# A mixture-of-experts stage on eight cores: the gate moved ahead of the product, the product kept in PSUM

## The chip, the cores and the metric

The kernel runs as one program on the eight cores of one Trainium2 chip; each core computes 16 of the 128 batches, 1024 tokens of 128 features, with no exchange between cores. The metric is the device time of one execution in microseconds (us), that of the slowest core. A core has the engines PE (matmul), DVE (VectorE), ACT (ScalarE), POOL (GpSimd) and SP (which here only issues DMAs). Each runs its own list of instructions in order; semaphores order them against each other.

## The reference

```python
x = x + tanh(g_xattn) * xattn(layernorm(x), ctx, ctx, mask, wq, bq, wk, bk, wv, bv)   # 16 heads of 8
x = x + tanh(g_ffn) * ffn(layernorm(x), gate_w, expert_bias, w1, w2, w3, sw1, sw2, sw3)

def ffn(x):
    logits = x @ gate_w.T
    sel = top_k(logits + expert_bias, 4)
    g = softmax over the four selected logits, 0 for the other experts     # [tokens, 16]
    routed = sum over e of g[:, e:e+1] * ((silu(x @ w1[e].T) * (x @ w3[e].T)) @ w2[e].T)
    return routed + (silu(x @ sw1.T) * (x @ sw3.T)) @ sw2.T
```

All matrices of an expert are 128 x 128. Every expert is computed for every token; the gate g weights it, and is 0 for most. A batch is 64 tokens, and attention stays inside a batch.

## The kernel before, in words

**Halves and steps.** The 1024 tokens are four quarters of 256. Attention runs by quarters; the expert stage runs by two halves (CHUNKS) of 512 tokens. In each half there are 17 *steps*, 16 experts and the shared one, and the text numbers them f = 0 to 33. Step 0 is the shared expert of the first half, steps 1 to 16 its experts 0 to 15; steps 17 to 32 are experts 0 to 15 of the second half, step 33 its shared expert. Attention of the second half runs in between the first steps of the first half.

**One step.** PE makes two products of 128 x 512, *up1* (w1) and *up3* (w3), each as three float16 matmuls of rounded parts and remainders (L485 to L487). ACT computes silu of up1 into `silu` (L736). DVE multiplies it with up3, read from PSUM, into `hid` (L984). POOL multiplies `hid` with the gate, `gate_b`, into `gated_hid` (L1074). The down product on PE then takes `gated_hid`. For steps 0 to 8 and 33 this is one float32 matmul (*plain*, L471). For steps 9 to 32 (`split`) ACT rounds `gated_hid` into `gated_h` (L748), DVE computes the remainder `gated_l` (L993), and PE makes three matmuls of the faster rounded type (L466 to L468). w2 is split in the same way beforehand, in four pieces (`w2_split`, L742 and L989); down 9 waits for all four.

**PSUM banks.** up1 and up3 take banks in turn from a ring: three banks in the first half, four in the second (H_RINGS). A bank of up1 is free when silu has read it, a bank of up3 when DVE's product has (`up`, `take`).

**Gates.** The router of a half (DVE, parts 0 to 7, `router`) gives the gates; PE transposes them (`gateT`), ACT copies them out of PSUM (L724). Experts 0 to 7 of the first half are spread over the partitions by PE and ACT (`spread`, L613 and L731). All others go by SP: written to DRAM (`gate_scr`, L421) and loaded back as a broadcast into `gate_b` in groups of two to four experts (L433). For the first half, these loads wait until POOL has finished the remainders of w1 and w3 (`w_rest`, four pieces, L1051), since their staging area lies in `gate_b`; for the second half a group waits until the first half's gating of these experts is done.

**Order.** One list, ORDER, written out in the file, gives the order of the work on all engines: every engine walks through it and takes what is its part of each entry. In the kernel before an entry has parts on several engines at once: `("up3", f)` is PE's up3, DVE's product and POOL's gating; `("up1", f)` is PE's up1 and ACT's silu; `("split", f)` is ACT's rounding and DVE's remainder; `("st", n)` is PE's scores, ACT's exponentials (L698, L700) and POOL's remainder of them (L1057).

Of the kernel before, what the change touches and what calls it, by code (L numbers as in the profile page):

```python
# [54 lines left out]
SPLIT = 9  # L55
ROUNDED = 4
# [12 lines left out]
    ("ln1_stats", 0), ("ln1_stats", 1), ("ln1_scale", 0), ("mask", 0), ("xT", 0), ("ln1_stats", 2),  # L69
    ("k_fast", 0), ("ln1_scale", 1), ("ln1_scale", 2), ("q_fast", 0), ("v", 0), ("v", 1), ("xT", 1),  # L70
    ("diag", 0), ("xT", 2), ("bias_v", 0), ("scores", 0), ("v_sum", 0), ("scores", 1), ("v_sum", 1),
    ("v_split", 0), ("max", 0), ("q_slow", 1), ("scores", 2), ("max", 1), ("scores", 3), ("q_rest", 1),
    ("k_slow", 1), ("max", 2), ("q_slow", 2), ("max", 3), ("k_rest", 1), ("neg", 0), ("maxT", 0), ("v", 2),
    ("q_rest", 2), ("v_sum", 2), ("k_slow", 2), ("q_stack", 1), ("v_split", 1), ("v_split", 2), ("k_stack", 1),
    ("k_rest", 2), ("diag", 1), ("q_stack", 2), ("k_stack", 2), ("router", 0, 6), ("max", 4), ("max", 5),
    ("ones", 0), ("w_rest", 0), ("st", 0), ("st", 1), ("st", 2), ("st", 3), ("scores", 4), ("scores", 5),
    ("w_high", 0), ("scores", 6), ("w_high", 1), ("scores", 7), ("max", 6), ("max", 7), ("diag", 2),
    ("neg", 1), ("maxT", 1), ("pv", 0), ("pv", 1), ("scores", 8), ("w_rest", 1), ("pv", 2), ("w_high", 2),
    ("max", 8), ("scores", 9), ("scores", 10), ("w_high", 3), ("w2_load", 0), ("st", 4), ("st", 5), ("st", 6),
    ("st", 7), ("norm", 0), ("max", 9), ("max", 10), ("scores", 11), ("pv", 3), ("max", 11), ("pv", 4),  # L80
    ("pv", 5), ("norm", 1), ("diag", 3), ("norm", 2), ("pv", 6), ("neg", 2), ("pv", 7), ("scores", 12),
    ("norm", 3), ("ln2_stats", 0), ("ln2_stats", 1), ("maxT", 2), ("scores", 13), ("max", 12), ("scores", 14),
    ("max", 13), ("ln2_scale", 0), ("gate_terms", 0), ("scores", 15), ("w_rest", 2), ("max", 14),
# [1051 lines left out]
```

## Time and profile before

| | us |
|---|---|
| median of 3 runs (lowest to highest) | 158.9 (158.01 to 159.03) |
| profiled execution | 158.8 |
| span of its slowest core, core 6 | 157.0 |
| spans of the eight cores | 153.2 to 157.0 |
| busy in the span: PE, DVE, ACT, POOL | 119.0, 114.8, 93.1, 92.8 |

The profile is of the slowest core. The span runs from its first to its last instruction. Times in rows are from the span's start. A busy time includes the latency of an instruction, and instructions of one engine overlap a little, on PE more than elsewhere; the pitch from one start to the next tells what one costs when they follow each other.

### The profile page before, as it was taken

To read this page: it belongs to the slowest core of one execution; us is meant where nothing else is said; L and a number is where in the kernel's file an instruction comes from. 1 tells how busy PE (TensorE), PEld (TensorE's weight loads), DVE (VectorE), ACT (ScalarE), POOL (GpSimd) and SP (SyncE) were. 2 spreads that over 40 slices of the span, in tenths; PEclk is the share of its full clock that TensorE was granted. 3 is DMA by queue.
4 is the path that set the end of the run, shared out by engine and by line. 5 is a ranking of instruction groups with operands and counts; after the bars stand their busy time and mean duration, and the time that the engine had idled before them with its cause. 6 is when DMAs were issued, how large, how long until landed. Compare 5 with 4: busy or idle time off the path is not lost.

```text
span 157.0 us, 2628 instructions; the slowest of 8 cores (153.2 to 157.0 us)
## 1 busy us (share of the span) xinstructions
PE 119.0 (76%) x795; PEld 66.8 (43%) x795; DVE 114.8 (73%) x282; ACT 93.1 (59%) x170; POOL 92.8 (59%) x92
## 2 busy tenths in 40 slices
PE   5219839815186434986999999799899999899892
PEld 1016625504063433444554544344454455455461
DVE  0347996447852999754595499869998988799952
ACT  3005632499879954789998373396466255676511
POOL 8922002074995856408999884493658597557700
PEclk9955985895555555598799999999999999999999
DMA  4882741356305300000000399927999999000004
GB/s 108 181 264 109 218 156 33 112 159 141 64 6 162 126 3 1 4 6 0 13 2 0 49 128 144 165 61 94 106 92 194 174 154 257 2 2 0 4 0 134
DMA packets 10623, 14.25 MB, mean 91 GB/s; under 512 B 1098, under 2 KB 6218, under 8 KB 10482
## 3 DMA queue, kind: packets, MB, share of 16 engines
q1 hardware_dynamic: 10058, 13.27, 41.4%
q10 hardware_dynamic: 552, 0.82, 1.7%
q8 instruction: 7, 0.11, 0.3%
q14 instruction: 6, 0.05, 0.1%
HBM read 12.64 MB, written 1.38 MB: 89 GB/s over the span
## 4 chain that ended last, share of the span: by engine, by line
PE 40%; DVE 24%; ACT 12%; DMA 8%; issue 8%; SPq 4%; POOL 1%; ACTq 1%; DVEq 0%; POOLq 0%
PE bank L485 7%; DVE gated_l L993 6%; PE bank L486 6%; PE bank L487 6%; DMA x_s<-in_x 5%; DVE hid L984 4%; DMA q_stack<-q_scr 3%; PE bank L471 3%; ACT q_diag L686 3%; SPq L408 2%; PE bank L466 2%; PE bank L501 2%; DVE row_max L935 2%; ACT probs_h L700 2%; PE bank L467 2%
## 5 line engine op out<-in xcount | busy, mean ns | idle before, releaser
L1074 POOL TENSOR_TENSOR gated_hid<-hid,gate_b 128x512 f32<-128x512 f32 x32 | 44.4, 1407 | 19.9 <-DVE hid L984 15.7
L736 ACT ACTIVATE silu<-bank 128x512 f32<-128x512 f32 x34 | 20.1, 597 | 19.6 <-PE bank L487 11.6
L993 DVE TENSOR_TENSOR gated_l<-gated_hid,gated_h 128x512 fp32r<-128x512 f32 x24 | 28.5, 1233 | 0.8 <-ACT gated_h L748 0.6
L485 PE MATMUL bank<-x_h,w_h 128*128 128x512 f16 x68 | 26.6, 392 | 1.6 <-DVE hid L984 1.5
L486 PE MATMUL bank<-x_h,w_l 128*128 128x512 f16 x68 | 26.5, 390 | 0.0
L487 PE MATMUL bank<-x_l,w_h 128*128 128x512 f16 x68 | 26.3, 386 | 0.0
L984 DVE TENSOR_TENSOR hid<-silu,bank 128x512 f32<-128x512 f32 x32 | 21.0, 681 | 4.3 <-POOL gated_hid L1074 1.7
L1057 POOL TENSOR_TENSOR probs_l<-probs,probs_h 128x512 f16<-128x512 f32 x16 | 18.1, 1155 | 9.5 <-ACT probs_h L700 9.4
L748 ACT ACTIVATE gated_h<-gated_hid 128x512 fp32r<-128x512 f32 x24 | 14.2, 625 | 6.1 <-POOL gated_hid L1074 3.4
L562 PE MATMUL bank<-q_diag,k_stack 100*64 100x256 f16 x64 | 7.4, 348 | 10.1 <-ACT probs_h L700 6.9
L1044 POOL TENSOR_TENSOR v_l<-v_s,v_h 64x256 f16<-64x256 f32 (+1 forms) x6 | 5.0, 839 | 16.1 <-ACT v_h L655 15.8
L935 DVE TENSOR_REDUCE row_max<-bank 128x8 f32<-128x512 f32 x16 | 10.4, 685 | 5.5 <-PE bank L545 5.5
L545 PE MATMUL bank<-k_stack,q_diag 98*128 98x64 f16 x128 | 8.7, 234 | 7.3 <-DVE q_diag L909 3.3
L466 PE MATMUL bank<-gated_h,w_h 128*128 128x512 f32 x24 | 12.3, 511 | 1.7 <-DVE gated_l L993 1.4
L485 PEld LDWEIGHTS bank<-x_h,w_h 128*128 128x128 f16 x68 | 6.7, 98 | 13.9 <-issue 9.8
L698 ACT ACTIVATE probs<-bank 128x512 f32<-128x512 f32 x16 | 9.8, 613 | 2.4 <-PE bank L562 2.4
L545 PEld LDWEIGHTS bank<-k_stack,q_diag 98*128 98x128 f16 x128 | 7.0, 123 | 9.5 <-DVE q_diag L909 3.8
L1051 POOL TENSOR_TENSOR w_l<-gate_b,w_h 128x640 f16<-128x640 f32 (+2 forms) x8 | 9.6, 1216 | 2.0 <-ACT w_h L669 2.0
L487 PEld LDWEIGHTS bank<-x_l,w_h 128*128 128x128 f16 x68 | 6.8, 100 | 8.5 <-issue 0.8
L700 ACT ACTIVATE probs_h<-bank 128x512 f16<-128x512 f32 x16 | 9.9, 618 | 0.2 <-PE bank L583 0.2
L471 PE MATMUL bank<-gated_hid,w_s 128*128 128x512 f32 x20 | 10.0, 597 | 0.0
L562 PEld LDWEIGHTS bank<-q_diag,k_stack 100*64 100x64 f16 x64 | 3.5, 130 | 14.1 <-issue 11.7
...
## 6 DMA issues: line engine op xcount, KB each, us to landing
gate_b<-gate_scr SPq DMA_DIRECT2D x4, 1024.0 KB, 18.1
gate_b<-gate_scr SPq DMA_DIRECT2D x2, 768.0 KB, 16.6
...
gate_b<-gate_scr SPq DMA_DIRECT2D x1, 512.0 KB, 7.2
...
```

The source lines that it names most:

```text
L466: pe.matmul(dst, w2_h[:, w, :], hi[:, :], start=(s == 0), stop=False)
L471: pe.matmul(bank[Y[c]][:, 0:CH], w2_s[:, w, :], gated_hid[f % GATED][:, :], start=(s == 0), stop=(s == STEPS - 1)).then_inc(w2_mm, 1)
L485: pe.matmul(dst[:, :], hi[:, w, :], x2_h[:, at], start=True, stop=False)
L486: pe.matmul(dst[:, :], lo[:, w, :], x2_h[:, at], start=False, stop=False)
L487: pe.matmul(dst[:, :], hi[:, w, :], x2_l[:, at], start=False, stop=True).then_inc(done, 1)
L545: last = pe.matmul(dst[:, at:at + SEQ], q_diag[0:SROWS, n % (2 * QB), g, 2 * jp:2 * jp + 2, :], k_stack[0:SROWS, g, n * SEQ:(n + 1) * SEQ] ...
L736: act.activation(silu[n % 2][:, :], bank[h_bank(n, 0)][:, :], ACT.Silu).then_inc(f_silu, 1)
L748: act.activation(gated_h[n % ROUNDED][:, :], gated_hid[n % GATED][:, :], ACT.Copy).then_inc(u_hi, 1)
L984: dve.tensor_tensor(dst[:, :], silu[n % 2][:, :], bank[h_bank(n, 1)][:, :], ALU.mult).then_inc(f_hid, 1)
L993: dve.tensor_tensor(gated_l[n % ROUNDED][:, :], gated_hid[n % GATED][:, :], gated_h[n % ROUNDED][:, :].bitcast(F32), ALU.subtract).then_in ...
L1057: pool.tensor_tensor(prob_l[n % RING][:, :], prob[n % RING][:, :], prob_h[n % RING][:, :], ALU.subtract).then_inc(p_lo, 1)
L1074: pool.tensor_tensor(gated_hid[n % GATED][:, :], hid[n % 2][:, :], gate_b[:, e, :], ALU.mult).then_inc(f_gated, 1)
```

## The change

1. **Gate first.** POOL multiplies the gate onto silu's output, into a new buffer `silu_g` (three of them); `hid` is gone. DVE multiplies `silu_g` with up3 from PSUM. So DVE's product comes behind POOL, where POOL came behind DVE.
2. **Product in PSUM.** For split steps DVE writes the product into the bank of up3, in place. ACT's rounding and DVE's remainder read it there. That bank is free when the remainder is done. Plain steps write to `gated_hid` in SBUF as before.
3. **Split steps** are 9 to 30 now; 31 and 32 are plain.
4. **Ring** of the second half: six banks; the first half keeps three.
5. **Order.** Each engine's part has an entry of its own now (`silu`, `gating`, `hid`, `round`, `remain`, `exp`, `p_rest`, `x1`, `v_high`, `v_rest`, `q_high`, `k_high`, `max_out`, `x2_high`, `gate_out`, `spread_out`), and the list is rewritten. Within one engine most of the sequence stays.

The parts of the new order that the text speaks of, by engine:

```
DVE:  ... | max 11 | norm 2 | neg 2 | norm 3 | ln2_stats 0 | ln2_stats 1 | max 12 | max 13 | max 14 | max 15 | x2_rest 0 | ...
DVE:  ... | norm 6 | ln2_stats 2 | hid 1 | norm 7 | hid 2 | hid 3 | hid 4 | ln2_stats 3 | x2_rest 2 | hid 5 | x2_rest 3 | hid 6
      | w2_split 0 | router 1.0 | hid 7 | router 1.1 | w2_split 1 | router 1.2 | hid 8 | router 1.3 | w2_split 2 | hid 9
      | router 1.4 | remain 9 | router 1.5 | hid 10 | router 1.6 | w2_split 3 | remain 10 | router 1.7 | hid 11 | remain 11 | ...
      | hid 17 | remain 17 | hid 18 | hid 19 | remain 18 | hid 20 | remain 19 | ...
POOL: ... | p_rest 13 | x1 5 | p_rest 14 | p_rest 15 | gating 1 | x1 6 | gating 2 | ln2_stats 2 | x1 7 | gating 3 | gating 4
      | w_rest 3 | ln2_stats 3 | gating 5 | gating 6 | ...
ACT:  ... | max_out 0 | w_high 1 | k_high 2 | w_high 2 | exp 0 | exp 1 | exp 2 | v_high 2 | exp 3 | diag 2 | max_out 1 | ...
      | silu 10 | round 9 | gexp 1 | w2_split 3 | silu 11 | round 10 | silu 12 | round 11 | gate_out 1 | round 12 | ...
PE:   ... | up1 10 | down 5 | up3 10 | down 6 | down 8 | up1 11 | up3 11 | down 9 | up1 12 | up3 12 | down 10 | gateT 1 | ...
      | down 17 | up3 20 | down 18 | up3 21 | up1 24 | down 19 | up1 25 | up3 22 | up1 26 | up3 23 | down 20 | out 0 | ...
```

The code, without the list and without renamed entries:

```diff
+PLAIN_LAST = 2
+GATING = 3
...
-        silu, hid = ([sb(f"{n}{i}", [128, CH]) for i in range(2)] for n in ("silu", "hid"))
+        silu = [sb(f"silu{i}", [128, CH]) for i in range(2)]
+        silu_g = [sb(f"silu_g{i}", [128, CH]) for i in range(GATING)]
...
-        H_RINGS = ((0, 1, 2), (0, 1, 2, 4))
+        H_RINGS = ((0, 1, 2), (0, 1, 2, 4, 6, 7))
...
-            return SPLIT <= f < LAST
+            return SPLIT <= f < LAST - PLAIN_LAST
...
+        def bank_released(f):
+
+            return (u_lo, f - SPLIT + 1) if split(f) else (f_gated, f + 1)
...
-                            sp.wait_ge(f_gated, EXPERTS * (n - 1) + group.stop)
+                            sp.wait_ge(f_sgate, EXPERTS * (n - 1) + group.stop)
...
-                    dst, hi, lo, done = take(h_bank(f, 1), f_hid, f + 1), w3_h, w3_l, h3_mm
+                    dst, hi, lo, done = take(h_bank(f, 1), *bank_released(f)), w3_h, w3_l, h3_mm
...
-                if step == "up1":
+                if step == "silu":
                     act.wait_ge(h1_mm, n + 1)
 
-                    after(act, f_hid, n - 1)
+                    if n >= 2:
+                        if expert(n - 2) >= 0:
+                            act.wait_ge(f_sgate, routed(n - 1))
+                        else:
+                            act.wait_ge(f_gated, n - 1)
...
-                if step == "split":
-
-                    gated_ready(act, n)
+                if step == "round":
+
+                    act.wait_ge(f_gated, n + 1)
                     after(act, w2_mm, n - ROUNDED + 1 if split(n - ROUNDED) else 0)
                     act.wait_ge(pv_mm, 2 * TILES)
-                    act.activation(gated_h[n % ROUNDED][:, :], gated_hid[n % GATED][:, :], ACT.Copy).then_inc(u_hi, 1)
+                    act.activation(gated_h[n % ROUNDED][:, :], bank[h_bank(n, 1)][:, :], ACT.Copy).then_inc(u_hi, 1)
...
-                if step == "up3":
+                if step == "hid":
                     dve.wait_ge(h3_mm, n + 1)
-                    dve.wait_ge(f_silu, n + 1)
                     if expert(n) < 0:
+                        dve.wait_ge(f_silu, n + 1)
+                        src = silu[n % 2]
+                    else:
+                        dve.wait_ge(f_sgate, routed(n + 1))
+                        src = silu_g[n % GATING]
+                    if split(n):
+                        dst = bank[h_bank(n, 1)]
+                    else:
 
                         after(dve, w2_mm, n - GATED + 1)
                         dst = gated_hid[n % GATED]
-                    else:
-                        after(dve, f_gated, gated(n - 1))
-                        dst = hid[n % 2]
-                    dve.tensor_tensor(dst[:, :], silu[n % 2][:, :], bank[h_bank(n, 1)][:, :], ALU.mult).then_inc(f_hid, 1)
+                    dve.tensor_tensor(dst[:, :], src[:, :], bank[h_bank(n, 1)][:, :], ALU.mult).then_inc(f_gated, 1)
...
-                    dve.tensor_tensor(gated_l[n % ROUNDED][:, :], gated_hid[n % GATED][:, :],
+                    dve.tensor_tensor(gated_l[n % ROUNDED][:, :], bank[h_bank(n, 1)][:, :],
                                       gated_h[n % ROUNDED][:, :].bitcast(F32), ALU.subtract).then_inc(u_lo, 1)
...
-                    pool.wait_ge(f_hid, n + 1)
-
-                    after(pool, w2_mm, n - GATED + 1)
-                    pool.tensor_tensor(gated_hid[n % GATED][:, :], hid[n % 2][:, :], gate_b[:, e, :], ALU.mult).then_inc(f_gated, 1)
+                    pool.wait_ge(f_silu, n + 1)
+
+                    after(pool, f_gated, n - GATING + 1)
+                    pool.tensor_tensor(silu_g[n % GATING][:, :], silu[n % 2][:, :], gate_b[:, e, :], ALU.mult).then_inc(f_sgate, 1)
```

## Rows read from the trace of the kernel before

**Rows 1.** The page's busy times, and the sum of busy times in stretches, 75 to 157 us.

```profile
PE 119.0 (76%) x795; PEld 66.8 (43%) x795; DVE 114.8 (73%) x282; ACT 93.1 (59%) x170; POOL 92.8 (59%) x92
...
sum 82.00, PE 75.41 PEld 38.74 DVE 66.31 ACT 46.43 POOL 53.23; mean PE 4.71 PEld 2.42 DVE 4.14 ACT 2.90 POOL 3.33
```

**Rows 2.** Groups by line, 105 to 157 us: busy us, mean ns | idle before, releasers.

```profile
L1074 POOL TENSOR_TENSOR gated_hid<-hid,gate_b 128x512 f32<-128x512 f32 x20 | 29.4, 1489 | 14.4 <-DVE hid L984 11.9 <-issue 2.0 <-DMA gate_b<-gate_scr 0.5
L993 DVE TENSOR_TENSOR gated_l<-gated_hid,gated_h 128x512 fp32r<-128x512 f32 x23 | 27.8, 1256 | 0.6 <-ACT gated_h L748 0.6
...
L748 ACT ACTIVATE gated_h<-gated_hid 128x512 fp32r<-128x512 f32 x23 | 13.6, 625 | 5.4 <-POOL gated_hid L1074 2.7 <-PE bank L468 1.4 <-issue 1.2
L984 DVE TENSOR_TENSOR hid<-silu,bank 128x512 f32<-128x512 f32 x19 | 12.4, 678 | 2.3 <-POOL gated_hid L1074 1.7 <-PE bank L487 0.6
...
L736 ACT ACTIVATE silu<-bank 128x512 f32<-128x512 f32 x20 | 11.8, 597 | 13.6 <-DVE hid L984 7.5 <-PE bank L487 6.0
```

**Rows 3.** Order of time on PE: start us, busy us, line; end of the expert stage last.

```profile
127.81 0.38 PE L485 MATMUL bank<-x_h,w_h 128*128 128x512 f16 x1
...
128.45 0.38 PE L485 MATMUL bank<-x_h,w_h 128*128 128x512 f16 x1
...
150.05 0.39 PE L466 MATMUL bank<-gated_h,w_h 128*128 128x512 f32 x1
...
150.73 0.39 PE L466 MATMUL bank<-gated_h,w_h 128*128 128x512 f32 x1
...
151.42 1.02 PE L471 MATMUL bank<-gated_hid,w_s 128*128 128x512 f32 x2
152.28 0.60 PE L629 MATMUL bank<-pack_a_s,v_s 128*128 128x128 f32 x4
```

**Rows 4.** Order of time on PE, waits in brackets with what ended them.

```profile
101.12 0.38 PE L485 MATMUL bank<-x_h,w_h 128*128 128x512 f16 x1 [0.88 <-DVE hid L984]
...
149.28 0.47 PE L466 MATMUL bank<-gated_h,w_h 128*128 128x512 f32 x1 [0.76 <-DVE gated_l L993]
```

**Rows 5.** Order of time on POOL: last weight remainder, gates of steps 9 and 19.

```profile
84.78 2.27 POOL L1051 TENSOR_TENSOR w_l<-gate_b,w_h 128x512 f16<-128x512 f32 x2
...
97.72 1.27 POOL L1074 TENSOR_TENSOR gated_hid<-hid,gate_b 128x512 f32<-128x512 f32 x1 [0.90 <-DMA gate_b<-gate_scr]
...
120.29 2.96 POOL L1074 TENSOR_TENSOR gated_hid<-hid,gate_b 128x512 f32<-128x512 f32 x2 [0.48 <-DMA gate_b<-gate_scr]
```

**Rows 6.** SP's issues in time, then DMA issues: KB each, us to landing.

```profile
100.88 0.33 SPq L421 DMA_DIRECT2D gate_scr<-xnT  x1
104.85 10.48 SPq L433 DMA_DIRECT2D gate_b<-gate_scr  x5
...
gate_b<-gate_scr SPq DMA_DIRECT2D x1, 1024.0 KB, 10.5
...
gate_b<-gate_scr SPq DMA_DIRECT2D x1, 768.0 KB, 15.0
gate_b<-gate_scr SPq DMA_DIRECT2D x1, 512.0 KB, 7.2
```

**Rows 7.** Order of time on DVE: a remainder while POOL has nothing to do.

```profile
99.68 0.69 DVE L993 TENSOR_TENSOR gated_l<-gated_hid,gated_h 128x512 fp32r<-128x512 f32 x1
```

**Rows 8.** Order of time on DVE, PE and POOL around the second half's first scores.

```profile
59.11 1.13 DVE L924 TENSOR_SCALAR gate_hl<-pack_b_s 128x16 f16<-128x16 f32 x1
...
62.94 1.06 PE L562 MATMUL bank<-q_diag,k_stack 100*64 100x256 f16 x8 [2.11 <-DVE row_max L935]
...
71.42 4.52 POOL L1057 TENSOR_TENSOR probs_l<-probs,probs_h 128x512 f16<-128x512 f32 x4 [4.35 <-ACT probs_h L700]
```

**Rows 9.** Order of time on DVE and ACT: router part 6, copy of the gates.

```profile
95.93 0.97 DVE L836 TENSOR_TENSOR masked<-shifted,gexp 128x64 f32<-128x64 f32 x1
...
100.27 0.59 ACT L724 ACTIVATE xnT<-bank 16x512 f32<-16x512 f32 x1 [0.62 <-PE bank L607]
```

More of the change, by code:

```diff
@@ L68 @@
 ORDER = [
[L69 to L83, printed above, removed]
@@ new lines @@
+    ("x1", 0), ("w_rest", 1), ("k_stack", 2), ("w_high", 2), ("router", 0, 6), ("exp", 0), ("exp", 1), ("st", 1),
+    ("st", 2), ("exp", 2), ("scores", 4), ("scores", 5), ("st", 3), ("max", 4), ("p_rest", 3), ("pv", 0),
+    ("scores", 6), ("pv", 1), ("v_high", 2), ("max", 5), ("scores", 7), ("max", 6), ("exp", 3), ("max", 7),
+    ("diag", 2), ("norm", 0), ("w_rest", 2), ("neg", 1), ("maxT", 1), ("gate_terms", 0), ("max_out", 1),
+    ("w2_load", 0), ("pv", 2), ("st", 4), ("w_high", 3), ("exp", 4), ("st", 5), ("max", 8), ("p_rest", 4), ("pv", 3),
@@ new lines @@
+    ("up3", 0), ("norm", 4), ("up3", 1), ("st", 12), ("p_rest", 11), ("router", 0, 7), ("exp", 12), ("gateT", 0),
+    ("st", 13), ("p_rest", 12), ("exp", 13), ("exp", 14), ("pv", 10), ("st", 14), ("p_rest", 13), ("gate_out", 0),
+    ("pv", 11), ("norm", 5), ("exp", 15), ("up1", 2), ("spread_out", 0), ("st", 15), ("x1", 5), ("p_rest", 14),
+    ("pv", 12), ("spread", 0), ("p_rest", 15), ("down", 0), ("spread_out", 1), ("norm", 6), ("spread", 1),
+    ("pv", 13), ("silu", 2), ("spread", 2), ("gating", 1), ("x1", 6), ("gating", 2), ("pv", 14), ("ln2_stats", 2),
@@ new lines @@
+    ("down", 6), ("w2_split", 2), ("hid", 9), ("router", 1, 4), ("remain", 9), ("down", 8), ("silu", 10),
+    ("up1", 11), ("round", 9), ("up3", 11), ("router", 1, 5), ("gating", 10), ("hid", 10), ("gexp", 1),
+    ("router", 1, 6), ("w2_split", 3), ("down", 9), ("remain", 10), ("gating", 11), ("up1", 12), ("silu", 11),
+    ("router", 1, 7), ("round", 10), ("hid", 11), ("up3", 12), ("down", 10), ("remain", 11), ("silu", 12),
+    ("gateT", 1), ("round", 11), ("up1", 13), ("gating", 12), ("up3", 13), ("gate_out", 1), ("hid", 12),
@@ L112 @@
+    ("down", 27), ("up3", 32), ("round", 30), ("down", 28), ("down", 29), ("gating", 32), ("hid", 32), ("down", 30),
+    ("up3", 33), ("hid", 33), ("down", 31), ("down", 32), ("down", 33), ("y", 1), ("out", 1),
 ]
@@ L1058, in _ @@
                                        ALU.subtract).then_inc(p_lo, 1)
-                if step == "norm":
+                if step == "x1":
                     pool.wait_ge(o_norm, n + 1)
                     pool.tensor_tensor(x1[:, n, :], x_s[:, n, :], att[:, n, :], ALU.add).then_inc(x1_add, 1)
-                if step == "up3" and expert(n) >= 0:
+                if step == "gating" and expert(n) >= 0:
                     e = expert(n)
```

101 lines of the change are left out of this document (63 added, 38 removed), and 10 rows, old and new, of the table ORDER.

## The prediction, made before the result was known

> **What bounds the kernel now.** I read the page first. PE is the busiest engine, 119.0 us of the span of 157.0 us, with DVE right behind [rows 1]. The busy time by stretches then separates the stages: from 75 us to the end PE is busy 75.4 of 82 us, DVE 66.3, POOL 53.2 [rows 1]. The grouped instructions of 105 to 157 us say what fills them [rows 2]. A step is one expert on one half of the tokens, f = 0 to 33. It costs DVE 0.68 us (product, L984) and 1.26 us (remainder, L993), together 1.94 us. It costs POOL 1.49 us (gate, L1074) and ACT 0.60 and 0.63 us. The order of time on PE gives its price by pitch, since busy times overlap [rows 3]: one up (three matmuls) every 0.64 to 0.65 us, one split down every 0.68 us, one plain down 0.86 us. A step is 2 x 0.645 + 0.69 = 1.98 us of PE, so DVE and PE are nearly level there, and PE leads.
>
> So I asked where PE waits after 101.12 us. Up to the last down's end at 152.28 [rows 3] stand 43 ups, 24 split and 3 plain downs: 27.7 + 16.6 + 2.6 = 46.9 us. The stretch is 51.2 us, so 4.3 us is waiting. Four waits are for DVE, 0.66 to 0.88 us each, the first and the last in [rows 4]. This is the whole prize in that stage: DVE may lose far more, PE can get back about 4 us.
>
> **What sets the pace ahead of it.** Gates of experts 8 to 15 come by DMA into memory that the staged weights occupy, so SP waits for POOL's last weight remainder, w_rest 3 (ends 84.78 + 2.27 = 87.05) [rows 5]. The issue right behind it lands 10.5 us later [rows 6], and POOL's gate of step 9 waits until 97.72 for it [rows 5]. The second half's gates are written out at 100.88 and issued from 104.85; the first 512 KB land after 7.2 us, the next 768 KB after 15.0 us [rows 6]. Step 19 (its expert 2) is the first to need those, and POOL waits for them at 120.29 [rows 5]. Both transfers are therefore on the edge already.
>
> **The change, part by part.**
> *Remainder from PSUM.* L993 has two operands in SBUF. With POOL quiet it takes 0.69 us [rows 7]; beside POOL the mean is 1.26 [rows 2]. L984, one operand in PSUM, keeps 0.68 beside the same POOL. I take 0.69 for the new remainder: 22 x 0.57 = 12.5 us less DVE busy time. On the path it is worth at most the 4 us above.
> *Product written to PSUM.* No row shows DVE writing PSUM. Bounds: 0.68 (reads PSUM, writes SBUF) and 1.26. I take 0.68, as the row is the same form but for the target; reading PSUM shows no extra cost in the rows, 0.68 against 0.69 [rows 2, 7]. The Trainium skill, "Perfetto Trace Analysis", section "Optimizing Scalar/DVE Operations", puts DVE's access overhead at about 60 ns on SBUF and 125 ns on PSUM, which speaks against the change; by it the sum below would be some 0.5 us longer (an estimate).
> *Rounding from PSUM.* ACT reads PSUM in 0.60 (L736) and SBUF in 0.63: nothing.
> *Gate before the product.* Same tiles, same POOL work: 1.27 us alone [rows 5]. But the chain grows: silu, gate, product, rounding, remainder, and only then is the PSUM bank of the product free; until now the product freed it. And the product now waits for the gate. At step 9 what stands queued behind that wait on DVE is router parts 4 to 7 of the second half, the last w2_split and products 10 and 11; PE's down 9 and SP's second gate load wait for these.
> *Two last steps no longer split.* PE +2 x 0.17 = 0.3 us; ACT and DVE lose two pieces of work that nothing waits for afterwards.
> *Output of the first half moved ahead of the end:* PE, DVE and SP have it off the tail, but there PE waits for ACT's last copy anyway. I cost it at nothing; the bound is a few tenths of gain. In the middle its four transposes cost PE 0.5 us.
> *Attention.* Orders change on all queues. SP issues the second query reload ahead of the last key write, DMAs that nothing needs sooner: nothing, up to 0.5 us either way. ACT rounds weights before the first exponentials instead of after them, which delays quarter 1 by under 1 us. Against that, gate_terms (1.13 us for 16 columns, as POOL is busy, and a second one like it) no longer stands between the row maxima for which the first scores of the second half wait 2.11 us [rows 8]. With 0.7 us for the norms of quarter 1, of which the first now runs ahead of the row maxima, I estimate these scores, and POOL's start on p_rest 10 (71.42 [rows 8]), 2.8 us earlier; bounds 0 and 3.5.
>
> **Step 9, the hinge.** From that start to the end of w_rest 3 POOL needed 87.05 - 71.42 = 15.6 us. The new POOL order puts gates 3 and 4 ahead of w_rest 3 (2 x 1.27) and one layer-norm pair behind it; net I estimate +0.8 (bounds 0 and 2.5, the two gates alone). And gate 3 now needs product 1 to free its bank, which needs gate 1, behind DVE's norm and statistics: I put 1.3 us on that (bounds 0 and 2.5). So w_rest 3 ends 2.8 - 0.8 - 1.3 = 0.7 us earlier, at 86.35. The transfer lands at 86.35 + 0.1 + 10.5 = 97.0, gate 9 starts. Then 1.27 + 0.68 + 0.63 + 0.69 = 3.3 us: bank free at 100.3. The first up of step 11 waits there, as the first half still has three banks. PE is ready for it earlier: from about 81, where up 4 gets its bank, 14 ups, 8 plain downs and some 1.5 us of small groups take 9.0 + 6.9 + 1.5, to 98.4.
>
> **The sum.** From 100.3 PE has 46 ups, 22 split downs, 3 plain ones, two groups of transposes: 29.7 + 15.2 + 2.6 + 0.9 = 48.4 us, so 148.7 without waits. Waits:
> 1. Down 9 needs the last w2_split, now behind router part 6 and product 10 on DVE. After remainder 9 come router part 5 (0.8), product (0.65), part 6 (1.2), w2_split (0.7): 103.6. The 1.2 for part 6 is its three links, the first of which took 0.97 beside POOL [rows 9]. PE arrives, two ups on, at 101.6: 2.0 us.
> 2. The ring of three banks: up to end of silu 0.65 + 0.2 + 0.60, then 1.27 + 0.68 + 0.63 + 0.69 = 4.7 us per two steps; PE needs 3.96. Over 3.5 pairs: 2.6 us. End 153.3 by PE and ring.
> 3. The gates of the second half. Router part 7 now stands behind remainder 10 on DVE (104.3), ends at 105.5; ACT's copy of the gates stands behind rounding 11, which waits for product 11: 106.8. From that copy to the issue the kernel before took 4.6 us (copy at 100.27, [rows 9]; issue 104.85). So 111.4 instead of 104.85, and the 768 KB land 15.4 us behind the first issue (0.4 + 15.0), at 126.9. Then gate 19 (1.27), product 19 and remainder 18 queued behind it on DVE (2 x 0.65): down 18 at 129.5. PE would be there at 100.3 + (48.4 - 26.9) + 2.0 + 2.6 = 126.4. Behind it 23 ups, 13 split and 3 plain downs and the transposes: 14.8 + 9.0 + 2.6 + 0.5 = 26.9: 156.4.
>
> The last down thus ends at 156.4 instead of 152.28: +4.1 us. The profiled execution took 158.8 us, 1.8 beyond its span, and the median of the runs is 158.9. **Forecast 162.9 us.**
>
> **The rivals.**
> *Gates land in time (about no change).* If the second half's transfers go faster than 15 us, or the router ends sooner, term 3 falls away: 153.3, +1.0, 159.8 us. For it: the first 512 KB took 7.2 us, and some of the 15.0 is queueing behind them. Against: the first half's megabyte took 10.5 us too, and the order on DVE fixes the late issue. The Trainium skill, "DMA: Bandwidth & Descriptors", section "Specifications", has about 358 GB/s from HBM for a core; by that figure the 1.25 MB would take some 3.7 us (an estimate) and this case would be the one to come. The trace disagrees, with 15.0 us [rows 6]. Chance 0.2.
> *Faster.* The attention's 2.8 us reach w_rest 3 whole, because gates 3 and 4 fit into POOL's idle pieces: gate 9 at 94.9, bank at 98.2. With DVE unstalled the w2_split and router are done when needed, and of the ring half stays, 1.3: 98.2 + 48.4 + 1.3 = 147.9, which is 4.4 less: 154.4 us. It decides where w_rest 3 ends by 85 and the gates' second write is issued by 105. For it: DVE loses 12.5 us of work and much stalling. Against: router part 7 is queued behind remainder 10 whatever its speed. Chance 0.27, as the 1.3 us and the 0.8 us of step 9 are estimates that no row fixes.
> *Much slower: PSUM gives nothing.* Product or remainder on PSUM cost DVE 1.26 each, or POOL stalls them all the same: the change then does not do what it says. DVE needs 2.5 us per step against PE's 2.0; over 17 steps of the second half that is 8 us, of which I count half as hidden in the waits above: 162.9 + 4 = 167 us. Only the unknown write to PSUM speaks for it. Chance 0.08.
>
> **The numbers.** Forecast 0.45, its own range 160.5 to 165.5 (w_rest 3 by +-1.5 us, transfer by +-1). The 1% that a measurement can tell here is 1.6 us. Faster 0.27, within 1% 0.2, slower 0.53. The range from 154.5 to 166.5 leaves out half of the fast case and of the slowest, 0.17 in all.
>
> **What would show it.** Right: L993's successor near 0.69 and POOL's gate near 1.27 throughout; POOL waiting for DMA at gate 9 near 97 and at gate 19 near 127; gate_scr written near 107; PE waits ahead of up 11, down 9 and down 18; the first up near 61.5. Wrong: gate_scr written before 102, or PE without gaps from 98 on. The weakest steps are the 1.3 us of coupling ahead of w_rest 3 and the transfer time.

## The result, and the profile after

The changed kernel takes 167.2 us (median of four runs, 166.79 to 167.5), the kernel before beside it 158.5 (158.01 to 159.03): a ratio of 1.054, interval 1.050 to 1.059. It is slower by 8.65 us, where 4.1 were forecast; 167.2 lies 0.7 us above the range.

Before, the spans of the eight cores lay between 153.2 and 157.0 us. Now they lie between 157.4 (core 6) and 165.5 (core 5): the median of the cores is 4.7 us later, the slowest 8.5. The profile is of core 5, of the execution that took 167.26. Four lines of its page, the busy time of the engines and the groups that answer to [rows 2] (busy time and mean ns behind the bar):

```profile
PE 125.0 (76%) x793; PEld 67.7 (41%) x793; DVE 99.6 (60%) x280; ACT 91.8 (55%) x168; POOL 88.7 (54%) x92
...
L1104 POOL TENSOR_TENSOR silu_g<-silu,gate_b 128x512 f32<-128x512 f32 x32 | 40.3, 1273 | 29.4 <-ACT silu L762 17.2
...
L1014 DVE TENSOR_TENSOR bank<-silu_g,bank 128x512 f32<-128x512 f32 x22 | 15.2, 693 | 12.8 <-POOL silu_g L1104 8.6
L1023 DVE TENSOR_TENSOR gated_l<-bank,gated_h 128x512 fp32r<-128x512 f32 x22 | 15.1, 689 | 7.7 <-ACT gated_h L774 7.5
```

The price of each operation came out as assumed: product into PSUM 0.69 us, remainder 0.69 in place of 1.26, gate 1.27. DVE is 15 us less busy. PE is still the busiest engine, and waits more: from 75 us to the end it is busy 79.0 of 90.5 us (the last three rows here), against 75.4 of 82 [rows 1]. Busy time by stretches, core 5: PE, its weight loads, DVE, ACT, POOL, then the granted clock (1.00 for 2.4 GHz, 0.50 for 1.2), the DMA share and GB/s:

```profile
75.00:95.00 20.00, 17.74 (x119) 8.23 (x118) 11.35 (x40) 14.62 (x28) 16.06 (x19) 0.91 0.16 21
95.00:125.00 30.00, 24.94 (x95) 11.91 (x93) 20.10 (x49) 12.11 (x22) 12.41 (x10) 0.94 0.47 83
125.00:166.00 41.00, 36.35 (x160) 19.26 (x158) 22.39 (x36) 18.72 (x35) 20.11 (x16) 0.97 0.43 99
```

POOL in order of time on core 5: p_rest 10 (POOL's remainder of the exponentials of scores 10), w_rest 3, gate 9, gate 19 (start, duration; idle time before it and what ended it in brackets). Gate n is POOL's gate operation of step n. The lines answer to [rows 8] and [rows 5]:

```profile
70.49 3.39 POOL L1087 TENSOR_TENSOR probs_l<-probs,probs_h 128x512 f16<-128x512 f32 x3 [0.42 <-ACT probs_h L722]
...
87.68 2.27 POOL L1081 TENSOR_TENSOR w_l<-gate_b,w_h 128x512 f16<-128x512 f32 x2
...
100.54 2.49 POOL L1104 TENSOR_TENSOR silu_g<-silu,gate_b 128x512 f32<-128x512 f32 x2 [2.84 <-DMA gate_b<-gate_scr]
...
131.12 3.75 POOL L1104 TENSOR_TENSOR silu_g<-silu,gate_b 128x512 f32<-128x512 f32 x3 [1.17 <-DMA gate_b<-gate_scr]
```

SP's DMAs of the second half's gates on core 5, as in [rows 6] (the first is their write to DRAM, called the second write below), and then those of PE's waits there, from 60 us on, that the text speaks of:

```profile
113.85 0.33 SPq L443 DMA_DIRECT2D gate_scr<-xnT  x1
116.92 6.85 SPq L455 DMA_DIRECT2D gate_b<-gate_scr  x5
```

```profile
70.55 0.41 PE L584 MATMUL bank<-q_diag,k_stack 100*64 100x256 f16 x4 [2.29 <-ACT probs_h L722]
71.78 1.05 PE L629 MATMUL bank<-pack_a_s,gate 128*48 128x128 f32 x4 [0.81 <-DVE gate L872]
...
108.17 0.50 PE L488 MATMUL bank<-gated_h,w_h 128*128 128x512 f32 x1 [2.54 <-DVE w_l L1019]
...
123.86 0.38 PE L507 MATMUL bank<-x_h,w_h 128*128 128x512 f16 x1 [1.10 <-DVE gated_l L1023]
133.93 0.47 PE L488 MATMUL bank<-gated_h,w_h 128*128 128x512 f32 x1 [0.66 <-DVE gated_l L1023]
```

The waits that were named are there: down 9 for the last w2_split (108.17), the ring of banks (123.86), down 18 behind gate 19 (133.93). All of it is late from w_rest 3 on: that ends at 89.95 in place of 86.35, gate 9 starts at 100.54 in place of 97.0, gate 19 at 131.1 in place of 126.9. The last is 4.2 us, and the forecast missed the time by 4.3.

What is not in the forecast stands in the clock. Core 5, and then core 6, the quickest, in stretches of 3 us:

```profile
67.00:70.00 3.00, 1.26 (x6) 0.39 (x4) 2.14 (x8) 2.70 (x5) 0.39 (x1) 1.00 0.02 5
70.00:73.00 3.00, 1.63 (x12) 0.84 (x12) 1.63 (x3) 2.36 (x5) 2.58 (x4) 0.78 0.01 3
73.00:76.00 3.00, 3.00 (x35) 1.22 (x31) 1.02 (x5) 2.57 (x5) 2.02 (x2) 0.50 0.02 5
76.00:79.00 3.00, 3.00 (x21) 1.59 (x20) 0.13 (x1) 2.25 (x5) 2.65 (x3) 0.58 0.04 11
...
110.00:113.00 3.00, 3.00 (x11) 1.88 (x10) 1.80 (x3) 1.09 (x2) 1.28 (x1) 0.56 0.00 0
```

```profile
70.00:73.00 3.00, 3.00 (x37) 1.41 (x35) 0.60 (x3) 2.92 (x7) 3.00 (x4) 0.51 0.00 0
73.00:76.00 3.00, 2.94 (x35) 1.66 (x33) 0.61 (x4) 2.95 (x6) 2.77 (x4) 1.00 0.07 16
```

Both fall after PE's wait near 68 us. Core 6 is back at 73; core 5 is at half clock from about 72 to 78, and again behind the 2.54 us at 108. The cores with w_rest 3 at 90.0, 3 and 5, are those with the long fall of some 7 us; on the other six, where the fall lasts some 3 us, it ends between 86.2 and 87.4.

A short fall is not new. In the kernel before, cores 0, 3, 4 and 6 fall for some 3 us between 70 and 77 us, behind waits of PE of 1.2 to 1.6 us, and all eight cores, with a fall or without, take 15.6 or 15.7 us from p_rest 10 to the end of w_rest 3. Nor do the waits alone decide how long a fall lasts: core 0 of the changed kernel has the same two waits as core 5 and comes back before 74 us. Its waits, and the clock there:

```profile
68.96 0.41 PE L584 MATMUL bank<-q_diag,k_stack 100*64 100x256 f16 x4 [2.23 <-ACT probs_h L722]
70.19 1.05 PE L629 MATMUL bank<-pack_a_s,gate 128*48 128x128 f32 x4 [0.82 <-DVE gate L872]
```

```profile
70.00:73.00 3.00, 2.81 (x32) 1.51 (x33) 0.13 (x1) 1.92 (x5) 2.28 (x3) 0.54 0.00 0
73.00:76.00 3.00, 2.82 (x33) 1.50 (x29) 1.15 (x5) 2.95 (x6) 2.54 (x3) 0.89 0.05 10
```

From gate 9 to the end of the span the kernel before takes 58.9 to 59.5 us on every core. The changed kernel takes 62.3 to 62.5 on cores 2, 4 and 6, where down 9 waits 0.55 us; 62.8 and 63.2 on cores 0 and 1, where it waits 2.5 us and the clock stays; and 64.1 to 65.0 on cores 3, 5 and 7, where it waits 2.4 or 2.5 us and the clock falls behind it for some 3 us. So every core loses some 3 us there, and cores 3, 5 and 7 lose 5 to 6.

The times and ratios of the runs below leave out executions in a second, slower state, in which one die runs longer than the other; the profiles of bank4, filler and best3 are of such executions, and only cores of the other die are read from them.

### The profile page after: what moved, and what is told of

It is laid out like the page before. It is cut to its first block, busy times and chain, and to the rows that moved or that the text cites. A ratio compares the mean times of both kernels' runs of the same rounds, so it can differ in the third digit from the quotient of the medians.

```text
span 165.5 us, 2618 instructions; the slowest of 8 cores (157.4 to 165.5 us)
## 1 busy us (share of the span) xinstructions
PE 125.0 (76%) x793; PEld 67.7 (41%) x793; DVE 99.6 (60%) x280; ACT 91.8 (55%) x168; POOL 88.7 (54%) x92
## 4 chain that ended last, share of the span: by engine, by line
PE 38%; DVE 23%; issue 12%; ACT 10%; DMA 7%; POOL 7%; SPq 1%; ACTq 1%; DVEq 0%; POOLq 0%
POOL silu_g L1104 6%; DMA x_s<-in_x 6%; PE bank L507 6%; PE bank L508 5%; PE bank L509 5%; DVE x L980 3%; PE bank L584 3%; ACT q_diag L708 3%; PE bank L488 3%; PE bank L493 2%; PE bank L567 2%; PE bank L489 2%; DVE gated_hid L1014 2%; DVE row_max L961 2%; PE bank L490 2%
## 5 line engine op out<-in xcount | busy, mean ns | idle before, releaser
L1104 POOL TENSOR_TENSOR silu_g<-silu,gate_b 128x512 f32<-128x512 f32 x32 | 40.3, 1273 | 29.4 <-ACT silu L762 17.2
L762 ACT ACTIVATE silu<-bank 128x512 f32<-128x512 f32 x34 | 20.4, 599 | 19.5 <-PE bank L509 16.4
L509 PE MATMUL bank<-x_l,w_h 128*128 128x512 f16 x68 | 26.8, 394 | 0.0
L1014 DVE TENSOR_TENSOR bank<-silu_g,bank 128x512 f32<-128x512 f32 x22 | 15.2, 693 | 12.8 <-POOL silu_g L1104 8.6
L1023 DVE TENSOR_TENSOR gated_l<-bank,gated_h 128x512 fp32r<-128x512 f32 x22 | 15.1, 689 | 7.7 <-ACT gated_h L774 7.5
L774 ACT ACTIVATE gated_h<-bank 128x512 fp32r<-128x512 f32 x22 | 13.0, 598 | 10.8 <-DVE bank L1014 10.0
L584 PE MATMUL bank<-q_diag,k_stack 100*64 100x256 f16 x64 | 9.0, 398 | 8.6 <-DMA q_diag<-maxT_s 5.1
L507 PEld LDWEIGHTS bank<-x_h,w_h 128*128 128x128 f16 x68 | 6.7, 98 | 17.2 <-issue 13.7
L493 PE MATMUL bank<-gated_hid,w_s 128*128 128x512 f32 x24 | 11.9, 613 | 0.0
L1014 DVE TENSOR_TENSOR gated_hid<-silu_g,bank 128x512 f32<-128x512 f32 x10 | 6.8, 686 | 4.4 <-POOL silu_g L1104 2.4
## 6 DMA issues: line engine op xcount, KB each, us to landing
gate_b<-gate_scr SPq DMA_DIRECT2D x4, 1024.0 KB, 16.1
```

What stands on the lines that cost most here:

```text
L493: pe.matmul(bank[Y[c]][:, 0:CH], w2_s[:, w, :], gated_hid[f % GATED][:, :], start=(s == 0), stop=(s == STEPS - 1)).then_inc(w2_mm, 1)
L507: pe.matmul(dst[:, :], hi[:, w, :], x2_h[:, at], start=True, stop=False)
L509: pe.matmul(dst[:, :], hi[:, w, :], x2_l[:, at], start=False, stop=True).then_inc(done, 1)
L584: last = pe.matmul(dst[64 * bb:64 * bb + 64, gg * 256:(gg + 1) * 256], k_stack[:, g, b * SEQ:(b + 1) * SEQ], q_diag[:, b % (2 * QB), g, :, :],
L762: act.activation(silu[n % 2][:, :], bank[h_bank(n, 0)][:, :], ACT.Silu).then_inc(f_silu, 1)
L1014: dve.tensor_tensor(dst[:, :], src[:, :], bank[h_bank(n, 1)][:, :], ALU.mult).then_inc(f_gated, 1)
```

## The experiments

All are measured against the kernel before, and the ratio of the changed kernel itself is 1.054. Where only entries of the order move, the diff shows the entries.

**Data flow or order?** Theory A: the longer hold on the banks, from silu to the remainder. Theory B: the new order. First each half of the change without the other.

```
oldorder: order of the kernel before, entries taken apart; DVE: ... hid f | remain f ...
oldflow:
-   product:  bank <- silu_g * up3     (behind the gate)
+   product:  hid <- silu * up3;  POOL: gated_hid <- hid * gate;  round, remain from gated_hid
```

> The data flow of the changed kernel (gate onto the activated half, product kept in PSUM, rounding and remainder read from PSUM), but the order of steps of the kernel before, its entries only taken apart, rounding and remainder right behind the product. Theory A (the longer hold on the three banks in steps 9 to 16 sets the loss): gate 9 starts near 96 as in the kernel before, but from gate 9 to gate 17 it still takes 25 us or more, where the kernel before took 19.6; total 163 or more. Theory B (the new order sets it: w_rest 3 behind two gates, the second half's router and the last w2_split behind product 9): gate 9 to 17 near 20 us, the second write of the gates near 101, total 157 to 160.

Measured: 194.9 us, ratio 1.231 (1.221 to 1.241). Gate 9 starts at 100.5 to 103.8, and gate 9 to gate 17 takes 35 us. Theory B's 20 us do not come; theory A's lower bounds are met, but by a loss of another size. The waits of PE from 95 to 160 us on core 6 say why (what was waited for: us in total, times, longest):

```profile
PE bank L509 <- DVE gated_l L1025: 16.4, 12, 3.7
```

With the remainder right behind the product, DVE stands still for ACT's rounding (16.1 us in the same stretch), and PE for the bank.

> The order of steps of the changed kernel (with the few moves that it needs), but the data flow of the kernel before: product from the activated half into SBUF, the gate behind it, rounding and remainder from SBUF, so that the product frees the bank. Six banks in the second half as in the change. Theory A: gate 9 to 17 falls from 27 to about 20 us, total 157 to 161. Theory B: gate 9 stays near 97 to 100, the second write stays near 107 or later, total 163 or more; DVE at 1.26 us a remainder can add to it. The lower granted clock of some cores (theory C, an effect of PE's gaps) should be seen only where the gaps are.

Measured: 183.3 us, 1.158 (1.148 to 1.167). Gate 9 to 17 takes 29 us, where theory A asked for 20, and gate 9 starts at 99.7 to 106.4. Each order fits its own flow, so this pair cannot share out the blame, and does not decide between A and B. What follows undoes single suspects in the changed kernel.

```
bank4:    first half, steps 9 to 16:  ring (0, 1, 2) -> (0, 4, 1, 2)
split17:  -SPLIT = 9   +SPLIT = 17     (steps 9 to 16 plain; down 7 goes behind down 6)
```

> The changed kernel with one edit: in steps 9 to 16 the ups turn over four banks in place of three (the fourth is bank 4, idle there), so that the bank that holds the product until its remainder is never the one the next gate projection needs. Theory A: gate 9 to gate 17 falls from 25 to 27 us to 20 to 22, total 160 to 162.5. Theory B: gate 9 and the second write hardly move (within 1 us of 100.5 and 113.9 on the same core), total within 1 us of 167.

Measured: 167.1 us, 1.056 (1.041 to 1.070): nothing. Gate 9 to 17 takes 25 to 27 us on cores 0 to 3, as without the edit. On core 3 one wait stands in place of the short ones:

```profile
112.40 0.38 PE L510 MATMUL bank<-x_h,w_h 128*128 128x512 f16 x1 [1.73 <-DVE gated_l L1026]
```

A fourth bank only moves the wait to the next remainder. Theory A, as a matter of the ring's size, falls.

> The changed kernel with steps 9 to 16 no longer split: no rounding and no remainder there, the product goes to SBUF and frees the bank at once; eight downs cost PE 0.86 in place of 0.68 us (1.4 us in all). Theory A: gate 9 to 17 under 22 us, total 160 to 162. Theory B: DVE is relieved of eight remainders (5.5 us) ahead of the router, so the second write of the gates also comes earlier, by up to 3 us, but gate 9 stays near 100 on the late cores; total 163 to 165.

Measured: 163.8 us, 1.032 (1.018 to 1.046). Gate 9 to 17 takes 21.5 to 22.5 us, and PE waits 0.3 us at most from 95 to 125 us. The spans fall into two sets of four cores, 154.1 to 155.5 and 160.9 to 162.4. On the quick set gate 9 to the end takes 59.8 us, nearly the 58.9 to 59.5 of the kernel before. So the 3 us that every core of the changed kernel loses there go with the rounding and remainder of steps 9 to 16; on its core 6 PE waits 2.5 us for these remainders, in four waits. All of the slow set have a second gap of PE at 67 to 72 us, 1.9 to 3.5 us for the first half's gates, and a long fall of the clock. That led to theory D.

**What makes the slow cores?** PE's second wait there is for three short operations of DVE. On core 3 of the changed kernel, DVE and then POOL:

```profile
69.44 0.23 DVE L870 TENSOR_TENSOR gate<-gexp,ginv 128x64 f32<-128x64 f32 x1
69.69 1.07 DVE L871 CAST gate<-gate 128x64 fp32r<-128x64 f32 x1
70.80 1.11 DVE L872 TENSOR_TENSOR gate<-gate 128x64 f32<-128x64 f32 x1
```

```profile
69.56 3.37 POOL L1087 TENSOR_TENSOR probs_l<-probs,probs_h 128x512 f16<-128x512 f32 x3
```

POOL starts three remainders at 69.56. The operation ahead of that takes 0.23 us, the two behind it 1.07 and 1.11; on core 6 these two come before POOL and take 0.19 and 0.23; on cores 0 and 5 the last of the three is held up alone, with 1.15 and 1.21. The Trainium skill, "SBUF — State Buffer", section "Who interferes with whom", has one port pair that DVE and GpSimd share and lock: a DVE instruction with two SBUF inputs contends with a GpSimd instruction that reads SBUF, casts can contend too, and the order of issue decides who is blocked. These rows agree: by POOL's mean of 1.12 us, each of the two ends some 0.1 us behind one of POOL's instructions.

```
hold:          POOL, p_rest 10:   +pool.wait_ge(g_done, 1)
w2early:       DVE, ACT:          w2_split 2 | +w2_split 3 | ... | hid 9 | ... | -w2_split 3
hold_w2:       both               hold_split17: hold and SPLIT = 17
```

> The changed kernel with one wait added: POOL starts on the probability remainder 10 only when DVE has the first half's gates done. In the changed kernel DVE's last two or three gate operations (L870 to L872, 0.20 to 0.23 us each) took 1.1 us each on the cores where POOL's three remainders started ahead of them, and there PE waits 0.8 to 1.9 us longer for the gates, its granted clock falls to half for 5 to 7 us, and w_rest 3 ends at 90 in place of 87. Theory D (this contention makes the slowest core): with the wait all eight cores have these operations at 0.2 us, w_rest 3 ends by 88 on all, the slowest core's span is 160 to 161.5, the time 162 to 163. Rival (the stall of the last w2_split behind product 9 makes it, theory E): w_rest 3 comes earlier but the time stays within 1.5 of 167. Rival (POOL's delay is as dear as DVE's): no change at all.

Measured: 167.7 us, 1.057 (1.050 to 1.064). The three operations take 0.19 to 0.23 us on every core, and nothing is gained: the first gap stays (2.1 to 2.5 us on cores 1, 3 and 7), POOL comes later, and the clock falls all the same, on seven cores for some 7 us. There p_rest 10 to the end of w_rest 3 takes 18.3 to 18.8 us; on core 7, with a fall of some 3 us, 17.0. So a long fall needs no held-up gate operation, and alone does not make a slow core. Core 3, a quick one here (156.9 us):

```profile
67.00:70.00 3.00, 2.81 (x28) 1.43 (x28) 0.25 (x2) 2.65 (x7) 2.64 (x3) 0.55 0.01 3
70.00:73.00 3.00, 3.00 (x36) 1.25 (x32) 1.15 (x5) 2.83 (x6) 2.74 (x4) 0.50 0.02 5
```

The contention is real, but is not the cause by itself: D falls as stated.

> The changed kernel with the last w2_split moved ahead of product 9 on DVE and ahead of silu 10 on ACT, so that it doesn't stand behind the wait for the gates' transfer. Theory E: PE's wait for w_l ahead of down 9 (2.54 us on the profiled core) is gone, the granted clock stays at 1.00 from 100 to 115 us on all cores, gate 9 to gate 17 falls from 27 to 25 on the disturbed cores and to 23 or 24 on the others, time 163.5 to 165. Theory D: w_rest 3 ends still at 90 on some cores; these alone set the time, so at most 2.5 us are gained. If the ring of banks or the chain of the gates sets steps 9 to 16, PE waits as long ahead of the next ups and nothing is gained.

Measured: 164.7 us, 1.039 (1.032 to 1.045), as theory E had it; the clock is 1.00 from 95 to 125 us on all cores. Gate 9 to 17 stays at 25 to 26.8, where 23 to 25 were expected, as another wait, for a remainder, takes part of the room. Core 0:

```profile
106.55 0.38 PE L508 MATMUL bank<-x_h,w_h 128*128 128x512 f16 x1 [1.61 <-DVE gated_l L1024]
```

> Both edits: POOL's remainder 10 waits for the gates, and the last w2_split stands ahead of product 9. Theories D and E together: no core falls in clock at 75 to 80 or at 105 to 110, spans of all cores within 2 us of one another, the slowest near 158, time 159 to 160.5, so about the time of the kernel before. If only one of the two matters, it equals that one alone.

Measured: 164.8 us, 1.038 (1.032 to 1.044): w2early alone.

> POOL's remainder 10 waits for the gates, and steps 9 to 16 are not split (no rounding, no remainder, product into SBUF, downs at 0.86 us). Without the wait, the three undisturbed cores had spans of 154.1 to 155.0 us and the other five up to 162.4. Theory D: all cores at 154 to 156, time 156 to 157.5, which is faster than the kernel before (158.9). Rival: the spread between the cores stays (another cause than the gates' operations), time 161 to 164.

Measured: 164.0 us, 1.032 (1.026 to 1.039): split17 alone. The spread stays (154.9 to 161.1), and so the rival holds.

**The order, step by step.**

```
down0:        PE:    + down 0 | st 12 | ...            (from behind spread 0)
wrest_early:  POOL:  + w_rest 3 | gating 3 | gating 4 | - w_rest 3
three:        down0, wrest_early and w2early      best1: down0, wrest_early, SPLIT = 17
```

> The changed kernel with one step of PE moved: the first down goes back to where the kernel before had it, ahead of the transposed scores 12 for which PE waits 1.6 to 2.3 us (for ACT's rounding of the probabilities, near 68 us). Theory D2 (the gap of 3 to 4.5 us of PE near 68 us lets the granted clock fall at 70 to 80 us, and w_rest 3 then waits for PE): the gap is cut by about 1 us, fewer cores fall or for a shorter time, w_rest 3 ends by 88 on most, time 164 to 166. Rival: the clock falls all the same, nothing changes: 166.5 to 168.

Measured: 166.5 us, 1.052 (1.045 to 1.058): no difference that can be told.

> The changed kernel with w_rest 3 moved ahead of the gates of steps 3 and 4 on POOL (2 x 1.27 us, and their waits for silu 3 and 4). Theory B of the prediction (the two gates and the coupling set w_rest 3, and so the transfer for gate 9): w_rest 3 ends 2.5 to 4 us earlier, 84 to 87, gate 9 starts at 93 to 96 by POOL and not by DMA, the second write of the gates 2 us earlier, time 163.5 to 165. Rival (gates 3 and 4 then come 2.3 us later, and PE, which waits for their products' banks, loses as much): w_rest 3 earlier but first ups behind 5 later, time 166 to 168.

Measured: 165.4 us, 1.044 (1.037 to 1.051). w_rest 3 ends at 82.7 to 86.2, no gate 9 waits for DMA, and the spans close to 158.3 to 161.8. Less comes of it than expected: gate 9 moves only to 95.8 to 99.3, and the second write to no earlier than 107.2.

> Three moves of order alone, data flow as in the changed kernel: w_rest 3 ahead of gates 3 and 4, the last w2_split ahead of product 9, the first down ahead of the transposed scores 12. If the three stalls are the loss and add up: 160 to 162. If what is left is the longer chain of steps 9 to 16 (silu, gate, product, rounding, remainder on banks and buffers), gate 9 to 17 stays at 24 to 26 and the time at 163 or above.

Measured: 167.5 us, 1.057 (1.051 to 1.064). The moves do not add up: the clock falls on all cores between 70 and 80 us, on three of them for some 7 us, and on cores 0, 2 and 6 once more near 90, where PE has waited for products behind the moved w_rest 3.

> Steps 9 to 16 not split, w_rest 3 ahead of gates 3 and 4, the first down ahead of the transposed scores 12. Cores without a fall of the clock had spans of 154.1 to 155 with the unsplit steps alone; with w_rest 3 off the path and fewer falls: slowest core 156 to 158, time 157.5 to 160. If the falls at 70 to 80 us stay on some cores and reach the end whole: 161 to 163.

Measured: 163.4 us, 1.034 (1.025 to 1.042), with spans of 154.2 to 160.8: the second case, or 0.4 us above it.

**Is it PE's gaps?**

```
filler:      PE: up3 1 computed four times over (same bank, same product)
gateT_late:  PE: st 12 | - gateT 0 | st 13 | pv 10 | st 14 | + gateT 0
calm_w2:     filler, gateT_late, w2early          calm17: filler, gateT_late, SPLIT = 17
```

> The changed kernel, in which PE computes the gate projection of step 1 (up3 1, three matmuls) four times over instead of once: 1.95 us more of PE work, which lies in the gap of 2.0 to 2.5 us that PE has ahead of the transposed scores 12. Clock theory (the gap makes the granted clock fall near 72 us, and the slow weights, scores and first ups then hold up w_rest 3): the clock stays at 1.00 from 67 to 76 us on most cores, w_rest 3 ends by 87.5 on them, time 163 to 165.5 (the wait for the gates stays on some). Rival (POOL's own chain holds w_rest 3): w_rest 3 as before the edit, 86 to 90, time 166.5 to 168.

Measured: 164.5 us, 1.041 (1.037 to 1.045), inside the range of the clock theory. Cores 3 and 2, each in the same two stretches; core 3 has 0.57 us of waiting left ahead of scores 12, core 2 waits 2.99 us for the gates:

```profile
70.00:73.00 3.00, 2.45 (x45) 1.35 (x45) 1.15 (x5) 2.97 (x7) 3.00 (x4) 1.00 0.03 5
73.00:76.00 3.00, 2.40 (x26) 1.27 (x22) 0.94 (x5) 2.96 (x6) 3.00 (x4) 1.00 0.04 11
```

```profile
70.00:73.00 3.00, 1.65 (x11) 0.77 (x12) 1.26 (x2) 0.00 (x0) 1.22 (x2) 0.62 0.00 0
73.00:76.00 3.00, 3.00 (x35) 1.30 (x35) 1.15 (x5) 2.96 (x6) 1.38 (x2) 0.50 0.02 5
```

Without the gap no fall: w_rest 3 ends at 85.3 on core 3, at 89.2 on core 2. On cores 0, 1 and 3 the clock stays at 1.00 from 65 to 92 us. Core 0 has two held-up gate operations (1.20 and 1.11 us) and no fall: it takes 18.4 us from p_rest 10 to the end of w_rest 3, where cores 1 and 3 take 16.9 and core 2, with three held-up operations and a long fall, 21.4.

> The changed kernel with PE's transposes of the first half's gates moved behind the transposed scores 13 and 14, so that these do not wait for DVE's gate operations. Clock theory: one gap is left, no core has the long fall (5 to 7 us), w_rest 3 ends by 88 on all, time 163.5 to 165.5. Rival: the transposes come 1 to 2 us later, the gates on POOL too, and nothing is gained: 166.5 to 168.5.

Measured: 165.2 us, 1.045 (1.040 to 1.050). w_rest 3 ends by 88.2 on seven cores (88.8 on the eighth). But cores 1 and 6 keep a fall of some 7 us near 70, which the theory excluded, and the five slowest cores, 160.9 to 164.2, are those whose clock falls once more between 103 and 111 us.

> The changed data flow with three edits: repeated up3 1 in the gap, the transposes of the gates behind the scores, the last w2_split ahead of product 9. If falls of the clock and the queue behind product 9 make up the loss of the slowest core: all spans 156.5 to 159.5, time 158.5 to 161. If not: 163 or more.

Measured: 163.6 us, 1.034 (1.030 to 1.037), with spans of 158.2 to 161.4 on the six cores without a fall near 75 us, and 161.8 and 162.5 on the two that still have one. That is the second case: by the ratios (0.021 x 158.5) these stalls are 3.3 us of the 8.65, and not the whole.

> Steps 9 to 16 not split, repeated up3 1 in the gap, and the transposes of the gates behind the scores. Clock theory: the spread of split17 (154.1 to 162.4) closes to 153.5 to 156.5, time 155.5 to 158.3, below the kernel before (158.2 to 158.9). Rival: the long falls stay on some cores and the time is 161 to 164 as in split17.

Measured: 160.6 us, 1.016 (1.012 to 1.021), between the clock theory's range and its rival's. In the profiled execution no core's clock falls from 65 to 125 us. The spans, by cores:

```profile
core 0: 159.1 us, clock 0.860
core 1: 154.5 us, clock 0.867
core 2: 158.2 us, clock 0.881
core 3: 154.6 us, clock 0.879
core 4: 157.2 us, clock 0.870
core 5: 153.8 us, clock 0.878
core 6: 154.4 us, clock 0.878
core 7: 155.5 us, clock 0.857
```

The four slow spans of split17, 160.9 to 162.4, are gone: that is the share of the gaps and the clock together. Cores 3 and 7 still have two held-up gate operations (1.11 to 1.18 us) and are quick. From p_rest 10 to the end of w_rest 3 all eight cores take 17.2 or 17.3 us. Core 0 ends 5.3 us behind core 5 for other reasons: it starts p_rest 10 1.9 us later, and waits longer for the transfer that gate 19 needs:

```profile
124.70 7.44 POOL L1107 TENSOR_TENSOR silu_g<-silu,gate_b 128x512 f32<-128x512 f32 x6 [2.31 <-DMA gate_b<-gate_scr]
```

```
best2: calm17; DVE: + router 1.4 to 1.7 | hid 9 | ... | + w2_split 1 to 3 | hid 12
               PE: + gateT 1 | down 8          ACT: silu 10 | + gate_out 1
best3: best2;  POOL: gating 3 | + w_rest 3 | gating 4
```

> As calm17, and on DVE the second half's router runs whole ahead of product 9, the last three w2_split behind it (the unsplit downs of steps 7 to 16 do not need them), the gates' transposes and their copy follow at once. If the late second transfer is what is left: the second write at 100 to 103 in place of 106 to 109, no wait for DMA at gates 19 and 25 (or under 1 us), all spans 153.5 to 156, time 155.5 to 157.5, below the kernel before (158.1 to 158.9). Rival (product 9 and with it steps 9 to 11 are held up by the router as much): 159 to 161.

Measured: 163.8 us, 1.040 (1.034 to 1.046), above both ranges. The second write comes at 100.6 to 102.8, and no gate from 17 on waits for DMA. But an up now waits for a late product, and on five cores the clock falls between 110 and 117 us. Core 2, without the fall:

```profile
109.46 0.38 PE L510 MATMUL bank<-x_h,w_h 128*128 128x512 f16 x1 [2.16 <-DVE gated_hid L1017]
```

> As best2, with w_rest 3 between the gates of steps 3 and 4 on POOL. w_rest 3 ends 1.3 us earlier, gate 9 no longer waits for DMA. If those waits still cost: 0.5 to 1 us less than best2. Rival (PE then waits longer for the product behind gate 4, and its gap near 85 us lets the clock fall): 1 to 3 us more.

Measured: 166.9 us, 1.052 (1.048 to 1.057), the rival: on core 0 the clock is at 0.50 near 88 us. No version tried beats the kernel before; calm17 comes nearest.

## Why the prediction was wrong, by its own steps

**Prices: right.** Remainder 0.69, gate 1.27, product into PSUM 693 ns; the ten that go into SBUF take 686. The Trainium skill, "Perfetto Trace Analysis", section "Optimizing Scalar/DVE Operations", has about 65 ns more for DVE on PSUM than on SBUF; these rows differ by 7, and the sum went by the rows. The rival "PSUM gives nothing" had 167 us, which is the time that came, but its mechanism did not: both operations take 0.69.

**Attention: a term that failed.** 2.8 us earlier were forecast, and p_rest 10 starts at 70.49 against 71.42 [rows 8]: 0.9, and 0.5 between the medians of the eight cores. The wait of 2.11 us is gone, but a longer one stands ahead of it, for the query reload of quarter 1: 3.7 or 3.8 us on every core, for which PE waited 0.6 us at most before. On core 5:

```profile
47.85 1.07 PE L584 MATMUL bank<-q_diag,k_stack 100*64 100x256 f16 x8 [3.69 <-DMA q_diag<-maxT_s]
```

The step had the delay of quarter 1 as "under 1 us" and SP's moved DMAs as "up to 0.5 us". Which of the moved entries makes it was not tried.

**Step 9, the hinge: the other term that failed.** From p_rest 10 to the end of w_rest 3 the sum had 15.6 + 0.8 + 1.3 = 17.7 us. Core 5 takes 19.5, core 3 20.4, core 0 18.3, the others 17.2 to 17.5. So 2.1 was right where the fall is short and no gate operation is held up, and 1.8 short on the core that sets the time. With the 1.9 us of attention that is the whole 3.6 us by which w_rest 3 is behind the forecast's 86.35.

**Terms put at nothing: held-up gate operations and the granted clock.** The prediction let PE run at full clock behind every wait, and had no price for DVE beside POOL's remainders at the gates. filler and calm17 show that with PE's first gap near 70 us filled the clock stays up, save on the core of filler that still waits 2.99 us for the gates. What each costs between p_rest 10 and w_rest 3, by rows: a short fall next to nothing (17.2 to 17.5 us with it, 17.2 or 17.3 without it in calm17); two held-up operations without a fall 1.5 (18.4 against 16.9, filler); a long fall without held-up operations 1.3 to 1.8 (18.3 to 18.8 against 17.0, hold); both 3 (20.4, core 3 of the changed kernel). Behind gate 9 the fall near 108 us adds 1 to 2 us (64.1 to 65.0 against 62.8 and 63.2 to the end). Since the time is that of the slowest of eight cores, an event that strikes two or three of them counts whole. Why the same waits end in a short fall on core 0 and in a long one on core 5, and why the clock falls behind down 9 on cores 3, 5 and 7 and not on 0 and 1, no run shows.

The median of the spans went up by 4.7 us, near the 4.1 that were forecast, but in part by luck: the forecast has 3.1 us of it for down 18, and there the wait is short or absent.

**From gate 9 to gate 19:** 29.9 us forecast, 30.6 measured on core 5, but of other parts. Down 9 waited 2.54 (2.0 forecast), the ring 2.1 (2.6), both in place. Down 18 waited only 0.66 where the sum has 3.1: PE itself came late, having run at half clock from 109 to 112. On core 6, without that, the stretch takes 27.7. Gate 19 waits for the transfer on cores 3 and 5 alone (0.27 and 1.17 us). The second write came 13.3 us behind gate 9 where the sum has 9.8 to the copy ahead of it (11.2 on core 6); the transfer took 14.2 us from its issue (15.4 forecast).

**The rivals.** "Faster" needed w_rest 3 by 85 and fell with it. "Gates in time" asked only that term 3 falls away. It does on six of the eight cores, and the three quickest end at 157.4 to 158.5 us, about the 158.0 of that rival (159.8 less 1.8); but the time is set by the other cores. That the remaining 2.6 us of calm17 are the second transfer is argued, not shown: best2 took its wait away and put another in its place.

**Steps 9 to 16.** The 25 us from gate 9 to gate 17 are not all loss against the 19 to 20 of the kernel before, as the new order also puts more of PE's work between the two: 10 or 11 downs, where it made 6. Behind gate 17 the changed kernel has 37 or 38 us left, the kernel before 40. The loss from gate 9 to the end is the fairer measure, some 3 us where the clock stays; a fourth bank does not change it (62.4 us and more on cores 0 to 3 of bank4), and leaving out rounding and remainder gives it back (split17, 59.8). Which of these two operations it is was not tried.
